# A second attention's turned-block copies, masks and output product

## The chip, the cores and the metric

One core of one Trainium2 chip. The metric is the device time of one execution of the whole program in microseconds. The profile comes from one execution; the engines are called PE (TensorE), DVE (VectorE), ACT (ScalarE), POOL (GpSimd) and SP (the queue that issues DMAs).

## The reference, cut to what matters

The program is two layers of attention and experts on `x` of 8 batches x 512 tokens x 128. The change lies in the causal attention inside the first layer's expert block, the second attention of the program: 16 heads of 64, with rotary embedding, biases and a residual.

```python
q = (xn @ q_w + q_b).reshape(b, s, H, HD).transpose(0, 2, 1, 3)   # H, HD = 16, 64; k and v alike
q = _rope(q, theta); k = _rope(k, theta)
scores = jnp.einsum('bhqd,bhkd->bhqk', q, k) * scale
scores = jnp.where(causal, scores, -jnp.inf)
attn = jax.nn.softmax(scores, axis=-1)
ctx = jnp.einsum('bhqk,bhkd->bhqd', attn, v).transpose(0, 2, 1, 3).reshape(b, s, H * HD)
attn_out = ctx @ o_w + o_b + xn
```

## The kernel before

`attn1` (from L792) writes out each engine's program by hand; engines meet at counted semaphores, and each works its list in order. It goes through 64 pairs of heads (8 batches x 8 pairs, `n`), each in three steps `g = 3n + k` by blocks of 128 queries, so that the causal half of the score matrix is left out (`BLOCKS`): step A (`k = 0`) is query block 3 against 512 keys, step B (`k = 1`) blocks 2 and 0 against 384 and 128 keys, step C (`k = 2`) block 1 against 256. Two score banks `s_ps` are used in turn, so a step's scores (`scores`, L906) wait for the exponentials of two steps before (L911). There is one bank `pt_ps` for turned probabilities, one bank `X` for projections, and one bank `Y` for the product against V and the output product.

A step goes: scores (L914) and mask (L919) on PE; row maxima on DVE (`maxima`, L1018); exponentials with row sums on ACT (`exps`, L1104); reciprocals on DVE (L1025); scaling on POOL (L1076); transposes on PE (`transposes`, L932), which wait for POOL and for the copy of the step before (L927); the copy of the turned blocks to SBUF on ACT (`keep`, L1115). After a pair's three steps PE multiplies with V (`values`, L946), and DVE adds a bias (`biased`, L1032). The mask is a product of bf16 halves in `halfb`: for each query block and head two products (`z` = 0 and 1, 64 rows each) add minus 1e30 above the diagonal; the rows of `z = 1` mask nothing in the first 64 columns.

The three passes of PE's loop, and where its waits lie:

- `k = 0`: scores of C of this pair; the query projection of pair n + 2 (L888); transposes of C of the pair before, which wait for the copy of B (`keep`).
- `k = 1`: scores of A of the next pair, which wait for B's exponentials; `values` of the pair before, which waits for the copy of C; the key projection of pair n + 2; transposes of A.
- `k = 2`: scores of B of the next pair; a value projection (L903); after a batch's last pair `output` (L955); transposes of B.

ACT's loop (L1133 on) per pass: the first block's exponentials of the next step, the copy of the turned blocks of two steps before, the second block's exponentials (step B alone has one), and with `k = 2` the copy of V (`copy_v`, L1123). At a batch's end ACT also copies the output product (`copy_o`, L1128), PE turns it by token (`by_token`, L962), and DVE adds it to the residual (`add`, L1037), which frees `Y` for the next pair's `values` (L942).

Of the kernel before, what the change touches and what calls it, by code (L numbers as in the profile page):

```python
# [15 lines left out]
P = 128  # L16
# [775 lines left out]
def attn1(nc, d, st):  # L792
# [5 lines left out]
    with ExitStack() as ctx:  # L798
# [16 lines left out]
        nmax, den, rden = ([sb(f"{name}{i}", [P, 4]) for i in range(4)] for name in ("nmax", "den", "rden"))  # L815
        e = two("e", [P, 2, NB, S])
        cx = sb("cx", [P, NPAIR, S])
        oT = sb("oT", [P, S])
        w_in = [sem(f"w_in{i}") for i in range(NPAIR)]
        wv_in, wo_in, xT_in = sem("wv_in"), sem("wo_in"), [sem("xT_in0"), sem("xT_in1")]  # L820
        tables_ready, qk_done, qk_read, sw_ready = sem("tables_ready"), sem("qk_done"), sem("qk_read"), sem("sw_ready")
        prod_ready, rot_ready, vp_done, v_ready = sem("prod_ready"), sem("rot_ready"), sem("vp_done"), sem("v_ready")
        s_done, max_ready, exp_done, rden_ready = sem("s_done"), sem("max_ready"), sem("exp_done"), sem("rden_ready")
        p_ready, pT_done, e_ready = sem("p_ready"), sem("pT_done"), sem("e_ready")
        ctx_done, cx_ready, o_done, oT_ready = sem("ctx_done"), sem("cx_ready"), sem("o_done"), sem("oT_ready")
        y_done, acc_ready = sem("y_done"), sem("acc_ready")
        x0_cleared, route_in, filled = sem("x0_cleared"), sem("route_in"), sem("filled")
        rc = st["rc"]
        block = ctx.enter_context(nc.Block())
# [2 lines left out]
        def width(i):  # L832
            return (i + 1) * P
# [37 lines left out]
        @block.tensor  # L871
        def _(pe):
            def project(n, c):

                b, k = n // NPAIR, n % NPAIR
                if c == 0:
                    pe.wait_ge(w_in[k], 16)
                    pe.wait_ge(xT_in[b % 2], 16 * (b // 2) + 16)
                    if n == 1:
                        pe.wait_ge(v_ready, NB)  # L880
                    elif n == 2:
                        pe.wait_ge(qk_read, 4)
                    elif n > 2:
                        pe.wait_ge(v_ready, min(NB + n - 2, 2 * B * NB))
                        pe.wait_ge(qk_read, 2 * n)
                else:
                    pe.wait_ge(qk_read, 2 * n + 1)
                nc.tensor.matmul(X[:, :], w[:, k, c * P:(c + 1) * P], xT[b % 2][:, :], start=True, stop=True)\  # L888
                    .then_inc(qk_done, 1)

            def project_v(i):

                group, t = i // NB, i % NB
                b, half = group // 2, group % 2
                if i == 0:
                    pe.wait_ge(wv_in, 16)
                    pe.wait_ge(qk_read, 2)
                elif i < NB:
                    pe.wait_ge(v_ready, i)
                else:  # L900
                    pe.wait_ge(xT_in[b % 2], 16 * (b // 2) + 16)
                    pe.wait_ge(qk_read, 2 * (i - NB + 3))
                nc.tensor.matmul(X[:, :], xT[b % 2][:, t * P:(t + 1) * P], wv[:, half * 512:(half + 1) * 512],  # L903
                                 start=True, stop=True).then_inc(vp_done, 1)

            def scores(g):  # L906

                n, out = g // 3, s_ps[g % 2]
                s = n % 2
                pe.wait_ge(rot_ready, 2 * n + 2)  # L910
                after(pe, exp_done, g - 1)  # L911
                for at, (i, c) in enumerate(BLOCKS[g % 3]):
                    for h, hh in enumerate(halves):
                        nc.tensor.matmul(out[:, h, c:c + width(i)], qT[s][hh, i * P:(i + 1) * P], kT[s][hh, 0:width(i)],  # L914
                                         start=(at == 0), stop=False, skip_group_check=True)
                for i, c in BLOCKS[g % 3]:
                    for z in range(2):
                        for h, hh in enumerate(halves):
                            last = nc.tensor.matmul(out[:, h, c + i * P:c + width(i)], st["halfb"][hh, 0, z, :],  # L919
                                                    st["halfb"][hh, 1, z, :], start=False, stop=z == 1,  # L920
                                                    skip_group_check=True)
                last.then_inc(s_done, 1)

            def transposes(g):

                pe.wait_ge(p_ready, g + 1)
                after(pe, e_ready, g)  # L927
                for i, c in BLOCKS[g % 3]:
                    for h in range(2):
                        for j in range(i + 1):  # L930
                            at = slice(c + j * P, c + (j + 1) * P)
                            last = nc.tensor.transpose(pt_ps[:, h, at], p[g % 4][:, h, at], st["ident"][:, :])  # L932
                last.then_inc(pT_done, 1)

            def values(n):

                k, s = n % NPAIR, (n // 4) % 2
                pe.wait_ge(e_ready, 3 * n + 3)
                pe.wait_ge(v_ready, NB * (n // 4) + NB)
                after(pe, cx_ready, n)  # L940
                if k == 0:
                    after(pe, acc_ready, n // NPAIR)  # L942
                for j in range(NB):
                    for h, hh in enumerate(halves):
                        at = (n % 4) * P + h * D1
                        last = nc.tensor.matmul(Y[hh, j * P:S], v_[s][:, j, at:at + D1], e[n % 2][:, h, j, j * P:S],  # L946
                                                start=(j == 0), stop=(j == NB - 1), skip_group_check=True)
                last.then_inc(ctx_done, 1)

            def output(b):  # L950

                pe.wait_ge(wo_in, 16)
                pe.wait_ge(cx_ready, NPAIR * (b + 1))
                for k in range(NPAIR):
                    last = nc.tensor.matmul(Y[:, :], wo[:, k, 0:P], cx[:, k, :], start=(k == 0), stop=(k == NPAIR - 1))  # L955
                last.then_inc(o_done, 1)

            def by_token(b):

                pe.wait_ge(oT_ready, b + 1)  # L960
                for t in range(NB):
                    last = nc.tensor.transpose(Y[:, t * P:(t + 1) * P], oT[:, t * P:(t + 1) * P], st["ident"][:, :])  # L962
                last.then_inc(y_done, 1)

            project(0, 0)
            project(0, 1)
            for i in range(NB):
                project_v(i)
            project(1, 0)
            scores(0)  # L970
            project(1, 1)
            scores(1)
            for g in range(steps + 4):
                n, k = g // 3, g % 3
                if g + 2 < steps:
                    scores(g + 2)
                if k == 0:
                    if n + 2 < n_pairs:
                        project(n + 2, 0)
                    if n >= NPAIR + 1 and n % NPAIR == 1:  # L980
                        by_token(n // NPAIR - 1)
                elif k == 1:
                    if 1 <= n <= n_pairs:
                        values(n - 1)
                    if n + 2 < n_pairs:
                        project(n + 2, 1)
                else:
                    if n + NB < 2 * B * NB:
                        project_v(n + NB)
                    if n >= NPAIR and n % NPAIR == 0:  # L990
                        output(n // NPAIR - 1)
                if 1 <= g <= steps:
                    transposes(g - 1)

        @block.vector
        def _(v):
# [35 lines left out]
                nc.vector.tensor_scalar(cx[:, k, :], Y[:, :], wo[:, k, P:P + 1], None, ALU.add).then_inc(cx_ready, 1)  # L1032

            def add(b):
                v.wait_ge(y_done, b + 1)
                at = st["acc"][:, b * NB:(b + 1) * NB, :]
                nc.vector.tensor_tensor(at, at, Y[:, :].rearrange("p (t d) -> p t d", d=P), ALU.add).then_inc(acc_ready, 1)  # L1037

# [6 lines left out]
            for g in range(steps + 4):  # L1045
                n, k = g // 3, g % 3
                if g < steps:
                    reciprocals(g)
                if g + 2 < steps:
                    maxima(g + 2)  # L1050
                if k == 0:
                    if n + 2 < n_pairs:
                        rotate(n + 2, 0)
                    if n >= NPAIR + 1 and n % NPAIR == 1:
                        add(n // NPAIR - 1)
                elif k == 1:
                    if 1 <= n <= n_pairs:
                        biased(n - 1)
# [34 lines left out]
        def _(a):  # L1093
# [28 lines left out]
                after(a, ctx_done, 4 * (group - 1))  # L1122
                nc.scalar.copy(v_[group % 2][:, t, :], X[:, :]).then_inc(v_ready, 1)  # L1123

            def copy_o(b):
                a.wait_ge(o_done, b + 1)
                after(a, y_done, b)
                nc.scalar.copy(oT[:, :], Y[:, :]).then_inc(oT_ready, 1)  # L1128

            for i in range(NB):  # L1130
                copy_v(i)
            exps(0, 0)
            for g in range(steps + 4):  # L1133
                n, k = g // 3, g % 3
                if g + 1 < steps:
                    exps(g + 1, 0)
                if 2 <= g <= steps + 1:
                    keep(g - 2)
                if g + 1 < steps:
                    exps(g + 1, 1)  # L1140
                if k == 2 and n + NB < 2 * B * NB:
                    copy_v(n + NB)
                if k == 2 and n >= NPAIR and n % NPAIR == 0:
                    copy_o(n // NPAIR - 1)


def route(nc, d, st):
# [2150 lines left out]
```

## Time and profile before

| | |
|---|---|
| Time, median of 3 runs (lowest, highest) | 2813.31 us (2807.66, 2823.85) |
| Span of the profiled execution | 2813.9 us |
| Second attention within it | from about 490 to 1322 us |
| Busy over the span: PE, DVE, ACT, POOL | 2130.0, 1809.8, 1188.4, 1000.5 us |
| DMA | 253.25 MB, mean 90 GB/s |

The profile is read in three steps. A windows view gives each engine's busy time in a stretch. The order of time of one engine then shows its work piece by piece: start, duration, what it writes and reads, how often in a row, and in brackets the idle time before it with what ended it. PE's products run into one another: a shown duration includes the time until the last result is there, so distances between starts tell what the engine needs. Last, the order of time of another engine tells what a late start waited for.

### The profile page before, as it was taken

The numbers are of one execution on the slowest core, as the hardware profiler recorded it, in microseconds if no ns is written. First come the engines' busy times: TensorE is split into PE (matmuls) and PEld (weight loads), VectorE is DVE, ScalarE is ACT, GpSimd is POOL, SyncE is SP. The second block draws the span as 40 slices with busy tenths as digits, with TensorE's granted clock in tenths as the row PEclk, the third lists the DMA queues.
The fourth block names the chain that finished last, engine by engine and source line by source line (L and its number), as shares of the span: only waits on it lengthen the run. The fifth ranks groups of instructions, "written<-read, shape, count | busy, mean of one in ns | idle before, by whom it ended". The sixth has DMA issues, their size and how long they took to land. (4 is left out here: it accounts for less than half of the span.)

```text
span 2813.9 us, 44220 instructions
## 1 busy us (share of the span) xinstructions
PE 2130.0 (76%) x15617; PEld 1369.8 (49%) x15617; DVE 1809.8 (64%) x3589; ACT 1188.4 (42%) x2623; POOL 1000.5 (36%) x1227
## 2 busy tenths in 40 slices
PE   5488888899999999997756823768966638759990
PEld 3244444455555555554435712436754524438880
DVE  8788876667667666763744444897976649933333
ACT  3266656456556555654312322441023325533330
POOL 4612120455555555552573474000000016733330
PEclk8699999899999999998558955895555557869995
DMA  3312120943144140000116833234332211225543
GB/s 114 107 25 45 26 47 14 254 154 112 58 154 154 35 135 5 1 1 1 34 52 207 251 90 85 64 90 136 90 112 66 64 47 36 48 80 184 183 149 93
DMA packets 223076, 253.25 MB, mean 90 GB/s; under 512 B 80134, under 2 KB 202154, under 8 KB 221514
## 3 DMA queue, kind: packets, MB, share of 16 engines
q1 hardware_dynamic: 188170, 201.69, 24.4%
q0 software_dynamic: 15008, 34.31, 4.2%
q10 hardware_dynamic: 19680, 14.42, 1.6%
q8 instruction: 127, 2.08, 0.3%
q14 instruction: 91, 0.75, 0.1%
HBM read 193.03 MB, written 125.41 MB: 113 GB/s over the span
## 5 line engine op out<-in xcount | busy, mean ns | idle before, releaser
L1104 ACT ACTIVATE a_p<-a_s_ps,a_nmax 128x512 f32<-128x512 f32 (+3 forms) x512 | 267.3, 548 | 98.1 <-DVE a_nmax L1018 98.1
L1018 DVE TENSOR_REDUCE a_nmax<-a_s_ps 128x2 f32<-128x1024 f32 (+3 forms) x256 | 204.9, 822 | 138.4 <-PE a_s_ps L919 133.2
L1076 POOL TENSOR_SCALAR a_p<-a_p,a_rden 128x512 f32<-128x512 f32 (+3 forms) x512 | 263.8, 535 | 13.2 <-DVE a_rden L1025 13.1
L696 DVE TENSOR_REDUCE a_shift<-a_s_ps 128x2 f32<-128x1024 f32 (+3 forms) x256 | 202.2, 820 | 52.8 <-PE a_s_ps L603 50.8
L1115 ACT COPY a_e<-a_pt_ps 128x1024 f32<-128x1024 f32 (+3 forms) x256 | 174.8, 715 | 110.1 <-PE a_pt_ps L932 110.1
L761 ACT ACTIVATE a_e<-a_s_ps 128x1024 f32<-128x1024 f32 (+1 forms) x192 | 166.2, 885 | 108.1 <-PE a_s_ps L603 107.9
L932 PEld LDWEIGHTS a_pt_ps<-ident,a_p 128*128 128x128 f32 x1280 | 146.5, 141 | 126.6 <-issue 66.3
L914 PE MATMUL a_s_ps<-a_kT,a_qT 64*128 64x512 f32 (+3 forms) x1024 | 191.5, 470 | 7.3 <-ACT a_p L1104 2.5
L932 PE MATMUL a_pt_ps<-ident,a_p 128*128 128x128 f32 x1280 | 173.0, 274 | 17.6 <-ACT a_e L1115 17.6
L3105 DVE TENSOR_TENSOR f_act<-f_silu,f_gu 128x256 f32<-128x256 f32 x156 | 65.8, 422 | 168.9 <-ACT f_silu L3084 168.7
L1069 POOL TENSOR_TENSOR a_qT<-a_t 128x512 f32<-128x512 f32 x64 | 81.3, 1271 | 230.8 <-DVE a_t L1011 166.0
L946 PE MATMUL a_y_ps<-a_e,a_v 128*64 128x512 f32 (+3 forms) x1024 | 155.6, 447 | 9.8 <-DVE acc L1037 4.7
L888 PE MATMUL a_x_ps<-a_xT,a_w 128*128 128x512 f32 x256 | 146.8, 656 | 7.2 <-DMA a_xT<-xfT_d 4.8
L1069 POOL TENSOR_TENSOR a_kT<-a_t 128x512 f32<-128x512 f32 x64 | 81.0, 1266 | 164.6 <-DVE a_t L1011 164.6
L2983 POOL DMA_INDIRECT y_d<-f_yr,f_xr x78 | 75.0, 961 | 181.1 <-DVE f_yr L3098 169.2
L3084 ACT ACTIVATE f_silu<-f_gu 128x256 f32<-128x256 f32 x156 | 60.1, 385 | 155.4 <-PE f_gu L3047 154.5
L1193 POOL DMA_INDIRECT x_d<-r_an,r_slot x96 | 95.1, 990 | 83.4 <-DVE r_slot L1261 54.4
L603 PE MATMUL a_s_ps<-halfb 64*128 64x128 bf16 x2048 | 123.8, 224 | 0.0
L2194 POOL MEMSET c_inv<- 128x4096 f32 x1 | 3.5, 3512 | 313.5 <-POOLq L82 313.5
L1104 ACT ACTIVATION_READ_ACCUMULATOR a_p<-a_s_ps,a_nmax 128x1 f32 x512 | 114.6, 224 | 0.0
L914 PEld LDWEIGHTS a_s_ps<-a_kT,a_qT 64*128 64x128 f32 x1024 | 84.9, 186 | 61.1 <-issue 44.6
L946 PEld LDWEIGHTS a_y_ps<-a_e,a_v 128*64 128x64 f32 x1024 | 70.5, 139 | 90.5 <-issue 59.2
(501 smaller groups left out, 5175.5 us busy)
## 6 DMA issues: line engine op xcount, KB each, us to landing
f_w<-in_wgud SPq DMA_DIRECT2D x39, 768.0 KB, 4.4
l_band<-in_fir_long SPq DMA_DIRECT2D x16, 768.0 KB, 4.5
x_w<-in_w POOLq DMA_DIRECT2D x78, 128.5 KB, 3.8
x_xr<-x_d SPq DMA_DIRECT2D x78, 128.0 KB, 3.9
y_d<-x_yr ACTq DMA_DIRECT2D x78, 128.0 KB, 3.9
parts_d<-p_parts SPq DMA_DIRECT2D x16, 384.0 KB, 2.5
a_qs<-parts_d SPq DMA_DIRECT2D x96, 64.0 KB
a_ks<-parts_d SPq DMA_DIRECT2D x96, 64.0 KB
```

Source lines behind the costliest of these rows:

```text
L603: last = nc.tensor.matmul(out[:, h, at:at + P], st["halfb"][hh, 0, z, :], st["halfb"][hh, kind, z, :], start=False, stop=z == 1, skip_grou ...
L696: last = nc.vector.tensor_reduce(shift[n % 2][:, i, :], bank_of("q", g)[:, :, c:c + (i + 1) * P], AX.X, ALU.max, negate=True)
L761: nc.scalar.activation(e[n % 4][:, :, at:at + w], bank_of("k", g)[:, :, 0:w], ACT.Exp, scale=scale)\
L888: nc.tensor.matmul(X[:, :], w[:, k, c * P:(c + 1) * P], xT[b % 2][:, :], start=True, stop=True)\
L914: nc.tensor.matmul(out[:, h, c:c + width(i)], qT[s][hh, i * P:(i + 1) * P], kT[s][hh, 0:width(i)], start=(at == 0), stop=False, skip_group ...
L932: last = nc.tensor.transpose(pt_ps[:, h, at], p[g % 4][:, h, at], st["ident"][:, :])
L946: last = nc.tensor.matmul(Y[hh, j * P:S], v_[s][:, j, at:at + D1], e[n % 2][:, h, j, j * P:S], start=(j == 0), stop=(j == NB - 1), skip_gr ...
L1018: last = nc.vector.tensor_reduce(nmax[g % 4][:, 2 * at:2 * at + 2], s_ps[g % 2][:, :, c:c + width(i)], AX.X, ALU.max, negate=True)
L1069: nc.gpsimd.tensor_tensor(dst[:, :], t1[c][:, :], t2[c][:, :], ALU.add).then_inc(rot_ready, 1)
L1076: last = nc.gpsimd.tensor_scalar(piece, piece, rden[g % 4][:, 2 * at + h:2 * at + h + 1], 1.0, ALU.mult, ALU.mult)
L1104: last = nc.scalar.activation(p[g % 4][:, h, c:c + width(i)], s_ps[g % 2][:, h, c:c + width(i)], ACT.Exp, bias=nmax[g % 4][:, col], accum_ ...
L1115: last = nc.scalar.copy(e[n % 2][:, :, 0:i + 1, i * P:(i + 1) * P], pt_ps[:, :, c:c + width(i)].rearrange("p h (j q) -> p h j q", q=P))
```

## The change

- ACT: in the passes `k = 0` and `k = 1` the copy of the turned blocks (`keep`) stands ahead of the exponentials of the next step; with `k = 2` it stays behind the first block's.
- The mask product with `z = 1` covers the last 64 of its block's 128 columns alone.
- `output` makes the product with tokens on the partitions: per block of 128 tokens eight products with `cx` as weights and `wo` as the moving operand, 128 columns each, in place of eight of 512 columns. `copy_o`, `by_token` and the tile `oT` go; `add` reads the product directly and stands ahead of `maxima(g + 2)`.

```diff
@@ scores
-  last = nc.tensor.matmul(out[:, h, c + i * P:c + width(i)], st["halfb"][hh, 0, z, :],
-                          st["halfb"][hh, 1, z, :], start=False, stop=z == 1,
+  last = nc.tensor.matmul(out[:, h, c + i * P + z * D1:c + width(i)], st["halfb"][hh, 0, z, :],
+                          st["halfb"][hh, 1, z, z * D1:], start=False, stop=z == 1,
...
@@ output
-  for k in range(NPAIR):
-      last = nc.tensor.matmul(Y[:, :], wo[:, k, 0:P], cx[:, k, :], start=(k == 0), stop=(k == NPAIR - 1))
+  for t in range(NB):
+      for k in range(NPAIR):
+          last = nc.tensor.matmul(Y[:, t * P:(t + 1) * P], cx[:, k, t * P:(t + 1) * P], wo[:, k, 0:P],
+                                  start=(k == 0), stop=(k == NPAIR - 1))
   last.then_inc(o_done, 1)
-
-def by_token(b):
-    pe.wait_ge(oT_ready, b + 1)
-    for t in range(NB):
-        last = nc.tensor.transpose(Y[:, t * P:(t + 1) * P], oT[:, t * P:(t + 1) * P], st["ident"][:, :])
-    last.then_inc(y_done, 1)
...
@@ add
-  v.wait_ge(y_done, b + 1)
+  v.wait_ge(o_done, b + 1)
@@ loop of the vector engine
   if g < steps:
       reciprocals(g)
+  if k == 0 and n >= NPAIR + 1 and n % NPAIR == 1:
+      add(n // NPAIR - 1)
   if g + 2 < steps:
       maxima(g + 2)
   if k == 0:
       if n + 2 < n_pairs:
           rotate(n + 2, 0)
-      if n >= NPAIR + 1 and n % NPAIR == 1:
-          add(n // NPAIR - 1)
@@ loop of the scalar engine
+  if k < 2 and 2 <= g <= steps + 1:
+      keep(g - 2)
   if g + 1 < steps:
       exps(g + 1, 0)
-  if 2 <= g <= steps + 1:
+  if k == 2 and 2 <= g <= steps + 1:
       keep(g - 2)
   if g + 1 < steps:
       exps(g + 1, 1)
   if k == 2 and n + NB < 2 * B * NB:
       copy_v(n + NB)
-  if k == 2 and n >= NPAIR and n % NPAIR == 0:
-      copy_o(n // NPAIR - 1)
```

## Rows read from the trace of the kernel before

**Rows 1.** Windows: us, busy (instructions) by engine, clock, DMA share, GB/s.
```profile
core 0: us, PE busy (x) PEld busy (x) DVE busy (x) ACT busy (x) POOL busy (x), PEclk, DMA share, GB/s
600.00:700.00 100.00, 96.90 (x620) 53.90 (x616) 66.66 (x132) 58.75 (x170) 53.08 (x81) 1.00 0.32 109
```

**Rows 2.** PE in order of time, one pair: start, us, line, out<-in, count, [idle].
```profile
705.42 1.12 PE L903 MATMUL a_x_ps<-a_wv,a_xT 128*128 128x512 f32 x2
706.38 1.04 PE L932 MATMUL a_pt_ps<-ident,a_p 128*128 128x128 f32 x8
707.35 0.70 PE L914 MATMUL a_s_ps<-a_kT,a_qT 64*128 64x256 f32 x4
707.89 0.28 PE L919 MATMUL a_s_ps<-halfb 64*128 64x128 bf16 x4
708.09 1.13 PE L888 MATMUL a_x_ps<-a_xT,a_w 128*128 128x512 f32 x2
709.42 0.63 PE L932 MATMUL a_pt_ps<-ident,a_p 128*128 128x128 f32 x4 [0.20 <-ACT a_e L1115]
710.13 1.13 PE L914 MATMUL a_s_ps<-a_kT,a_qT 64*128 64x512 f32 x4
711.06 0.31 PE L919 MATMUL a_s_ps<-halfb 64*128 64x128 bf16 x4
711.42 2.37 PE L946 MATMUL a_y_ps<-a_e,a_v 128*64 128x512 f32 x16
...
716.95 1.12 PE L903 MATMUL a_x_ps<-a_wv,a_xT 128*128 128x512 f32 x2
```

**Rows 3.** PE in order of time at the batch end that follows.
```profile
717.91 7.03 PE L955 MATMUL a_y_ps<-a_cx,a_wo 128*128 128x512 f32 x16
724.78 1.04 PE L932 MATMUL a_pt_ps<-ident,a_p 128*128 128x128 f32 x8
...
730.43 1.08 PE L946 MATMUL a_y_ps<-a_e,a_v 128*64 128x512 f32 x4 [0.67 <-DVE acc L1037]
```

**Rows 4.** ACT in order of time, the pair of rows 2.
```profile
706.58 0.59 ACT L1123 COPY a_v<-a_x_ps 128x512 f32<-128x512 f32 x1 [1.33 <-PE a_x_ps L903]
707.07 0.59 ACT L1104 ACTIVATE a_p<-a_s_ps,a_nmax 128x384 f32<-128x384 f32 x1
...
708.19 1.08 ACT L1115 COPY a_e<-a_pt_ps 128x768 f32<-128x768 f32 x2
709.13 0.41 ACT L1104 ACTIVATE a_p<-a_s_ps,a_nmax 128x128 f32<-128x128 f32 x1
...
709.74 0.24 ACT L1104 ACTIVATION_READ_ACCUMULATOR a_p<-a_s_ps,a_nmax 128x1 f32 x1
...
710.73 0.64 ACT L1115 COPY a_e<-a_pt_ps 128x512 f32<-128x512 f32 x1
...
715.76 1.01 ACT L1115 COPY a_e<-a_pt_ps 128x1024 f32<-128x1024 f32 x1 [1.65 <-PE a_pt_ps L932]
```

**Rows 5.** PE in order of time, second layer's experts.
```profile
2602.24 1.95 PE L3055 MATMUL f_y<-f_w,f_act 128*128 128x128 f32 x16
2604.02 0.60 PE L3046 MATMUL f_gu<-f_xT,f_w 128*128 128x256 f32 x2
```

**Rows 6.** ACT and DVE in order of time, after the last output product.
```profile
1319.71 0.59 ACT L1128 COPY a_oT<-a_y_ps 128x512 f32<-128x512 f32 x1 [11.93 <-PE a_y_ps L955]
...
1321.04 0.69 DVE L1037 TENSOR_TENSOR acc<-acc,a_y_ps 128x512 f32<-128x512 f32 x1 [8.62 <-PE a_y_ps L962]
```

**Rows 7.** PE's weight loads in order of time.
```profile
717.91 0.19 PEld L955 LDWEIGHTS a_y_ps<-a_cx,a_wo 128*128 128x128 f32 x1 [0.24 <-issue]
```

**Rows 8.** PE in order of time at the tail, and windows there.
```profile
1284.03 0.63 PE L932 MATMUL a_pt_ps<-ident,a_p 128*128 128x128 f32 x4 [1.94 <-ACT a_e L1115]
1284.74 2.08 PE L914 MATMUL a_s_ps<-a_kT,a_qT 64*128 64x512 f32 x4
...
1270.00:1275.00 5.00, 3.98 (x25) 1.97 (x26) 3.51 (x10) 4.30 (x15) 3.53 (x6) 1.00 0.00 2
1285.00:1288.00 3.00, 3.00 (x12) 1.04 (x13) 0.93 (x1) 0.98 (x4) 1.74 (x4) 0.50 0.00 0
```

More of the change, by code:

```diff
@@ L817, in attn1 @@
         cx = sb("cx", [P, NPAIR, S])
-        oT = sb("oT", [P, S])
         w_in = [sem(f"w_in{i}") for i in range(NPAIR)]
@@ L824, in attn1 @@
         p_ready, pT_done, e_ready = sem("p_ready"), sem("pT_done"), sem("e_ready")
-        ctx_done, cx_ready, o_done, oT_ready = sem("ctx_done"), sem("cx_ready"), sem("o_done"), sem("oT_ready")
-        y_done, acc_ready = sem("y_done"), sem("acc_ready")
+        acc_ready = sem("acc_ready")
+        ctx_done, cx_ready, o_done = sem("ctx_done"), sem("cx_ready"), sem("o_done")
         x0_cleared, route_in, filled = sem("x0_cleared"), sem("route_in"), sem("filled")
@@ L979, in _ @@
                         project(n + 2, 0)
-                    if n >= NPAIR + 1 and n % NPAIR == 1:
-                        by_token(n // NPAIR - 1)
                 elif k == 1:
@@ L1053, in _ @@
                         rotate(n + 2, 0)
-                    if n >= NPAIR + 1 and n % NPAIR == 1:
-                        add(n // NPAIR - 1)
                 elif k == 1:
@@ L1123, in copy_v @@
                 nc.scalar.copy(v_[group % 2][:, t, :], X[:, :]).then_inc(v_ready, 1)
[L1125 to L1128, printed above, removed]
             for i in range(NB):
```

## Prediction

> **What bounds the kernel now.** The windows view shows that in the second attention TensorE (PE) is busy 97% of the time, ScalarE (ACT) 59% and VectorE 67%, at a granted clock of 1.00 [rows 1]. So PE's own order of time comes first, and in it the reader looks for distances longer than the same work needs elsewhere. One pair of heads takes 11.53 us: from the value projection at 705.42 to the next at 716.95 [rows 2]. Of the distances between the first starts of the 64 products against V, which 711.42 and 730.43 stand for, 52 are 11.52 to 11.53 us, 7 are 19.0 (a batch ends there, as between these two) and 4 at the tail lie between 9.9 and 12.2 [rows 2, 3].
>
> Undisturbed work, start to start [rows 2]: a projection 0.96 (705.42 to 706.38), eight transposes 0.97 (706.38 to 707.35), so four some 0.53; the scores of step C with four mask products 0.74 (707.35 to 708.09); the scores of step A 0.93, and 0.20 for masks (707.89 to 708.09). Against this three starts are late. C's transposes start at 709.42; the projection ahead of them would have let them go at 709.05: 0.37 late, and PE's row names the copy L1115 as releaser. The scores of A start at 710.13 instead of 709.95: 0.18. The product against V starts at 711.42 instead of 711.26: 0.16. Together 0.71 us a pair.
>
> ScalarE's order tells what each waits for [rows 4]. The copy of B's turned blocks starts at 708.19 and ends at 709.27, 0.15 ahead of 709.42. B's last exponential ends at 709.98, 0.15 ahead of 710.13; that score bank may be overwritten only then. The copy of C ends at 711.37, 0.05 ahead of 711.42. From 706.58 to 711.37 ScalarE has no gap: copy of V, exponentials, copy B, exponentials, copy C. So this run of ScalarE, not PE, sets the end of that half of the pair.
>
> **The copies moved ahead.** Nothing is added or removed; the order of one stretch changes. Count from the value projection's start (705.42 is 0). B's eight transposes run from 0.96; their last result is there at 2.00 (706.38 + 1.04), and ScalarE starts 0.04 after such a result, as its copy of V does (PE ends at 706.54, ACT starts at 706.58) [rows 2, 4]. Before, ScalarE used the time until then for B's first exponentials; now it idles from 1.65 (707.07) and copies at 2.04. Then:
> - copy B takes 0.94 to the next instruction (708.19 to 709.13), so B's exponentials start at 2.98; its signal goes out 1.08 after 2.04, at 3.12;
> - PE is free for C's transposes at 0.96 + 0.97 + 0.74 + 0.96 = 3.63: no wait, a gain of 0.37;
> - the 384-wide exponentials take 1.12 (707.07 to 708.19), the 128-wide 0.85 to the end of the last accumulator read (709.13 to 709.98): the bank is free at 4.95, and PE's scores of A start 0.15 later, at 5.10. PE could have started at 3.63 + 0.53 = 4.16, so it waits 0.94 here, where it waited 0.18;
> - copy C follows at 4.95 at the latest, 0.64 long, done at 5.59, and is no longer last: the product against V follows the scores, 0.93 + 0.20 later, at 6.23. Before it stood at 6.00.
>
> So two waits go and the third grows past their sum: +0.23 us a pair. Queued behind the moved copy of B on ScalarE are both exponential groups of B; behind them come PE's scores, VectorE's maximum and A's exponentials. These shift by up to 0.35 and have room: before its copy of A ScalarE idles 1.65 us until PE's transposes [rows 4]. The second half of the pair (711.42 to 716.95, 5.53 us) holds no PE wait.
>
> **Half-width masks.** Per pair four blocks have one mask product (both heads side by side) cut from 128 to 64 columns. Four products take 0.20, so one side-by-side pair of 128 columns 0.05 [rows 2]; half the columns save 0.027 at most, and nothing if the load of weights or the issue sets the distance. A loss is excluded: the same instructions move fewer columns. Three of the four lie on the path (A's one, B's two; C's is under ScalarE's run), so 0 to 0.08 us a pair. I take the middle, 0.04, as no row is nearer to either end. The Trainium skill, "TensorE: Matmul & The Clock Gate", section Back-to-back issue gap, puts a 64-column product at the floor of starts of about 25 ns against 56 for 128 columns; by that the three would save some 0.09 us a pair, an estimate that makes the sum about +5 us.
>
> Net +0.19 us (0.15 to 0.23) for 52 pairs: **+9.9 us** (7.8 to 12.0).
>
> **Output product by token.** Before, 16 products of 512 columns take 724.78 - 717.91 = 6.87 us [rows 3]. Now there are 64 of 128 columns, with a new 128-column load each. The nearest row is the expert product L3055, same shape and type: 16 take 2604.02 - 2602.24 = 1.78 us, 0.111 each [rows 5]. 64 x 0.111 = 7.12, so +0.25 us per batch. The copy on ScalarE and four transposes on PE go; before, that copy stood ahead of B's exponentials, and the product against V waited 0.67 us for VectorE's add. From B's transposes to that product it was 730.43 - 724.78 = 5.65 [rows 3]; now it is as in any pair, 6.23 - 0.96 - 0.01 = 5.26: -0.39. With the masks of the other half (-0.03) a batch end changes by -0.17 us, 7 of them by **-1.2**. The add moves in front of a maximum in VectorE's queue; its 0.69 us [rows 6] lies under the transposes and scores (0.97 + 0.74) for which this maximum waits anyway, so it costs nothing, and 0.69 us a batch if that cover were gone. After the last batch nothing hides: the add can start where the copy started, 1319.71 in place of 1321.04 [rows 6], less the 0.25: **-1.1**.
>
> Sum: 9.9 - 1.2 - 1.1 = +7.6, about +8 us, with some 2 us either way for the four distances of the tail. The profiled execution's span is 2813.9 and the median of three runs 2813.3 (2807.7 to 2823.9), so they agree and the sum is put on the median: 2821 us. Other stages don't change.
>
> **Rivals.**
> 1. *Exposed weight loads, slower.* All 64 loads of the output product could stand in the open, load and product in turn. One such load shows 0.19 us [rows 7] beside a step of 0.111: 64 x 0.19 = 12 us per batch, 97 for eight, giving 2918; with 0.111 exposed, 57 us and 2878. It decides as soon as a step takes over 0.13. Against it: the load at 717.91 starts together with the product that starts there, on the same rows of the array, and sixteen such steps went through in 1.78 us [rows 3, 5, 7]. 4%. The Trainium skill, same page, section The mechanism, states the rule behind this rival: a load overlaps running products only where the row groups differ; here the trace differs from it.
> 2. *Clock, slower.* PE will idle 0.94 us in one piece per pair. At the tail it idled 1.94 before 1284.03; after that the granted clock was 0.50 and four score products took 2.08 us, not the 1.13 of 710.13. With an idle piece of 0.9 in 1270 to 1275 (PE busy 3.98 of 5.00) it stayed at 1.00 [rows 2, 8]. The new pair looks like the latter. If every pair fell, 52 x 0.95 = 49 us for the scores alone: 2870 or more. 4%.
> 3. *The exponentials don't decide, faster.* If the scores of A found their bank free (ScalarE some 0.9 us quicker than these rows), the 0.71 us would go: 52 x 0.71 = 37, with the batch ends 2774; half of it gives 2794. For it: the first wait does go. Against it: ScalarE works in order, and 2.98 + 1.12 + 0.85 is made of measured rows. 9%.
> 4. *Same mechanism, larger*: no mask gain and the tail against us, +14 us or more: 16%.
>
> **How the numbers follow.** The measurement can tell some 0.5% (14 us) from no change. The forecast within 14 us either way: 67%. Faster by more: rival 3, 9%. Slower by more: rivals 1, 2 and 4, 24%. The range 2806 to 2838 takes the forecast with the spread of the runs and rival 4; left out are rivals 1 to 3, 17%.
>
> **What would show it.** In PE's order of time after: C's transposes start right after the projection, the scores of A wait near 0.94 us for ScalarE's exponentials, the product against V doesn't wait, 11.72 us a pair. On ScalarE the copy of B starts 0.04 after B's transposes with some 0.4 us idle ahead of it. The output product takes 7.1 us per batch, and the distance at batch ends is near 18.84. The prediction is wrong if A's scores start less than 0.2 us after C's transposes end, if a step of the output product takes over 0.13 us, or if the granted clock falls between 600 and 1200 us.

## The result and the profile after

The changed kernel takes 2818.1 us (median of 20 runs, 2812.7 to 2825.0) against 2813.2 for the kernel before (20 runs, 2807.4 to 2823.9): a ratio of 1.0019, with 95% between 1.0011 and 1.0027. That is 4.9 us slower, within the 0.5% called no change ahead, and in the forecast direction. The two profiled executions have the same span, 2813.9 us, so single executions say nothing of 5 us; the stage is therefore read part by part.

PE in order of time, changed kernel, one pair and the batch end that follows (lines are numbered one to a few lower than before; L913 is the scores, L945 the product against V). It answers to [rows 2, 3]:

```profile
708.30 1.12 PE L902 MATMUL a_x_ps<-a_wv,a_xT 128*128 128x512 f32 x2
709.26 1.04 PE L931 MATMUL a_pt_ps<-ident,a_p 128*128 128x128 f32 x8
...
710.94 1.13 PE L887 MATMUL a_x_ps<-a_xT,a_w 128*128 128x512 f32 x2
711.91 0.60 PE L931 MATMUL a_pt_ps<-ident,a_p 128*128 128x128 f32 x4
713.38 1.13 PE L913 MATMUL a_s_ps<-a_kT,a_qT 64*128 64x512 f32 x4 [0.88 <-ACT a_p L1096]
714.32 0.28 PE L918 MATMUL a_s_ps<-halfb 64*128 64x128 bf16 x4
714.53 2.37 PE L945 MATMUL a_y_ps<-a_e,a_v 128*64 128x512 f32 x16
...
720.00 1.12 PE L902 MATMUL a_x_ps<-a_wv,a_xT 128*128 128x512 f32 x2
720.96 7.31 PE L955 MATMUL a_y_ps<-a_wo,a_cx 128*128 128x128 f32 x64
728.10 1.04 PE L931 MATMUL a_pt_ps<-ident,a_p 128*128 128x128 f32 x8
...
733.37 1.94 PE L945 MATMUL a_y_ps<-a_e,a_v 128*64 128x512 f32 x10
```

The reader is to see three things. C's transposes start at 711.91, right behind the projection: the first wait of [rows 2] is gone. The scores of A come 5.08 us after the value projection (713.38 - 708.30; before 4.71) and have ScalarE's exponentials as releaser: 0.94 lie between the free start (711.91 + 0.53) and 713.38. The product against V follows at 6.23 without a wait. A pair takes 11.70 us (708.30 to 720.00), in all 52 places; the seven batch ends take 18.84 (733.37 - 714.53), before 19.0. The 64 output products take 728.10 - 720.96 = 7.14 us, 0.112 each.

ACT in order of time, changed kernel, the same pair and the next; it answers to [rows 4]:

```profile
709.46 0.59 ACT L1115 COPY a_v<-a_x_ps 128x512 f32<-128x512 f32 x1 [1.28 <-PE a_x_ps L902]
710.33 1.07 ACT L1107 COPY a_e<-a_pt_ps 128x768 f32<-128x768 f32 x2 [0.28 <-PE a_pt_ps L931]
711.29 0.60 ACT L1096 ACTIVATE a_p<-a_s_ps,a_nmax 128x384 f32<-128x384 f32 x1
...
713.01 0.23 ACT L1096 ACTIVATION_READ_ACCUMULATOR a_p<-a_s_ps,a_nmax 128x1 f32 x1
713.10 0.61 ACT L1107 COPY a_e<-a_pt_ps 128x512 f32<-128x512 f32 x1
...
721.16 0.58 ACT L1115 COPY a_v<-a_x_ps 128x512 f32<-128x512 f32 x1 [1.28 <-PE a_x_ps L902]
729.18 1.07 ACT L1107 COPY a_e<-a_pt_ps 128x768 f32<-128x768 f32 x2 [7.43 <-PE a_pt_ps L931]
```

Copy B waits for the transposes (710.33 is 2.03 after the projection), B's exponentials follow and end at 713.24, and the scores start 0.14 later. At a batch end the same copy holds ScalarE for 7.43 us under the output product.

From the first product against V to the end of the last add the stage takes 790.7 us in the trace of before and 792.4 after. The parts: 52 pairs x (11.70 - 11.525) = +9.1; 7 batch ends x -0.165 = -1.2; the four distances of the tail, 11.31 + 12.23 + 10.97 + 9.91 = 44.4 before and 10.79 + 10.79 + 9.13 + 8.21 = 38.9 after, = -5.5; after the last product against V, 13.9 and 13.1, = -0.8. That is +1.6. Ahead of the first product against V the stage took 1.4 us more (42.6 and 44.0). The first pair already has the new order there, and from 514 to 516 us the granted clock was 0.50 in this trace and 1.00 in that of before, so this part is not the edits' alone. The tail holds stretches at a low granted clock too; what is left of -5.5 without them is worked out below.

PE in order of time at the tail, changed kernel, against [rows 8]:

```profile
1290.82 0.66 PE L931 MATMUL a_pt_ps<-ident,a_p 128*128 128x128 f32 x4 [0.54 <-POOL a_p L1068]
1292.65 1.13 PE L913 MATMUL a_s_ps<-a_kT,a_qT 64*128 64x512 f32 x4 [1.17 <-ACT a_p L1096]
```

The windows view of the same place:

```profile
1290.00:1295.00 5.00, 3.29 (x24) 1.59 (x22) 1.97 (x3) 3.90 (x15) 3.94 (x8) 1.00 0.00 0
```

Where the kernel before idled 1.94 us ahead of C's transposes and then ran at a granted clock of 0.50, this one idles 0.54 ahead of them and 1.17 ahead of the scores of A, and stays at 1.00.

### The profile page after: what moved, and what is told of

It reads as the page before. It is cut to its first block and busy times, and to the rows that moved or that the text cites. A ratio compares the mean times of both kernels' runs of the same rounds, so it can differ in the third digit from the quotient of the medians.

```text
span 2813.9 us, 44909 instructions
## 1 busy us (share of the span) xinstructions
PE 2095.6 (74%) x15969; PEld 1393.9 (50%) x15969; DVE 1810.5 (64%) x3589; ACT 1188.4 (42%) x2615; POOL 999.1 (36%) x1227
## 3 DMA queue, kind: packets, MB, share of 16 engines
q8 instruction: 130, 2.13, 0.3%
## 5 line engine op out<-in xcount | busy, mean ns | idle before, releaser
L913 PE MATMUL a_s_ps<-a_kT,a_qT 64*128 64x512 f32 (+3 forms) x1024 | 191.1, 469 | 57.0 <-ACT a_p L1096 57.0
L945 PE MATMUL a_y_ps<-a_e,a_v 128*64 128x512 f32 (+3 forms) x1024 | 153.7, 443 | 2.3 <-ACT a_e L1107 2.3
L913 PEld LDWEIGHTS a_s_ps<-a_kT,a_qT 64*128 64x128 f32 x1024 | 84.8, 186 | 111.4 <-issue 93.4
L945 PEld LDWEIGHTS a_y_ps<-a_e,a_v 128*64 128x64 f32 x1024 | 68.3, 137 | 77.4 <-issue 60.7
```

## Experiments

The theory: in the old order ScalarE's run from the copy of V to the copy of C sets half a pair; the copy of B moved ahead ties that run to PE's transposes and makes it end later for the scores, while the copy of C moved ahead and the other two parts gain. The rivals: the output product's 64 weight loads cost, or ScalarE's load as such sets the pair. Ratios are against the kernel before on the same chip, with 95% intervals.

**One part at a time.** Order alone:

```diff
 # the kernel before, loop of the scalar engine
+if k < 2 and 2 <= g <= steps + 1:
+    keep(g - 2)
 if g + 1 < steps:
     exps(g + 1, 0)
-if 2 <= g <= steps + 1:
+if k == 2 and 2 <= g <= steps + 1:
     keep(g - 2)
```

> The kernel before with the moved copies alone. Theory (copies ahead of the exponentials make the score bank free later): a pair takes 11.76 us instead of 11.53 (+0.23, no mask gain), a batch end stays near 19.0 because the product against V waits for VectorE's add there anyway; 52 pairs give +12, the four distances of the tail give back about 5 as in the changed kernel, so +7 us, ratio 1.0025. Rival (the loss comes from the output product's 64 weight loads, the order is free or gains): a pair at 11.53 or less, ratio at most 1.000.

Measured: 1.0032 (1.0022 to 1.0043), 2825.7 us. A pair takes 11.78, a batch end 19.0, the tail 40.8. PE in order of time, this kernel:

```profile
709.67 1.12 PE L903 MATMUL a_x_ps<-a_wv,a_xT 128*128 128x512 f32 x2
...
713.30 0.60 PE L932 MATMUL a_pt_ps<-ident,a_p 128*128 128x128 f32 x4
714.76 1.13 PE L914 MATMUL a_s_ps<-a_kT,a_qT 64*128 64x512 f32 x4 [0.86 <-ACT a_p L1104]
...
715.93 2.37 PE L946 MATMUL a_y_ps<-a_e,a_v 128*64 128x512 f32 x16
...
721.45 1.12 PE L903 MATMUL a_x_ps<-a_wv,a_xT 128*128 128x512 f32 x2
```

The scores of A start 5.09 after the projection and the product against V 6.26, as in the changed kernel: the slowdown is the order's, without masks or output product.

Masks alone:

```diff
-out[:, h, c + i * P:c + width(i)] ... st["halfb"][hh, 1, z, :]
+out[:, h, c + i * P + z * D1:c + width(i)] ... st["halfb"][hh, 1, z, z * D1:]
```

> The kernel before with the half-width masks alone. Theory: the first half of a pair is set by ScalarE's run, so only the two narrow pairs of step B in the second half count, 0.025 us each: a pair at 11.48, in all -3 us, ratio 0.999. Rival (all four narrow products count wherever they stand): 11.42 a pair, -6 us, ratio 0.998.

Measured: 0.9978 (0.9968 to 0.9987), 2811.0 us. A pair takes 11.47, 0.055 less: the theory's number of products on the path, at the upper bound each. B's eight mask products now take 0.27 us and not the 0.32 between 705.10 and 705.42 of the trace before. PE in order of time, first the kernel before, then this kernel:

```profile
705.10 0.39 PE L919 MATMUL a_s_ps<-halfb 64*128 64x128 bf16 x8
```

```profile
704.67 0.34 PE L919 MATMUL a_s_ps<-halfb 64*128 64x128 bf16 x8
704.94 1.12 PE L903 MATMUL a_x_ps<-a_wv,a_xT 128*128 128x512 f32 x2
```

The ratio is the rival's (0.998), and the theory's 0.999 lies just outside the interval; the pair in the trace, 11.47 against 11.48 and 11.42, decides for the theory. Pairs and batch ends (18.92) explain 52 x 0.055 + 7 x 0.08 = 3.4 of the 5.8 us; where the rest comes from is not shown. In the new order (11.78 to 11.70) the same edit gives 0.08, as three products then lie on the path.

Output product by token alone, with the add ahead of the maximum:

```diff
-for k in range(NPAIR):
-    nc.tensor.matmul(Y[:, :], wo[:, k, 0:P], cx[:, k, :], ...)
+for t in range(NB):
+    for k in range(NPAIR):
+        nc.tensor.matmul(Y[:, t * P:(t + 1) * P], cx[:, k, t * P:(t + 1) * P], wo[:, k, 0:P], ...)
...
-copy_o(n // NPAIR - 1)
-by_token(n // NPAIR - 1)
```

> The kernel before with the output product by token alone (add moved, copy and transposes gone). Theory: the 64 products take 7.14 us instead of 6.87, but ScalarE no longer waits for the output and does step B's first exponentials under it, so from B's transposes to the product against V it takes 4.3 us in place of 5.65: a batch end at 17.9 instead of 19.0, with the end of the stage -9 us, ratio 0.997; other pairs stay at 11.53. Rival (64 loads cost): a batch end over 19.0, ratio 1.001 or more.

Measured: 0.9966 (0.9953 to 0.9978), 2806.9 us. Pairs stay at 11.52, batch ends take 18.0. ACT in order of time, this kernel:

```profile
716.57 0.59 ACT L1096 ACTIVATE a_p<-a_s_ps,a_nmax 128x384 f32<-128x384 f32 x1
717.14 0.59 ACT L1096 ACTIVATE a_p<-a_s_ps,a_nmax 128x384 f32<-128x384 f32 x1
724.11 1.07 ACT L1107 COPY a_e<-a_pt_ps 128x768 f32<-128x768 f32 x2 [6.29 <-PE a_pt_ps L931]
```

Both 384-wide exponentials are done before the output product is; in the changed kernel (729.18 above) they come behind the copy that waits for it. So the three parts do not add up: 0.32 - 0.22 - 0.34 makes -0.24%, and together they measure +0.19%. Of these 12 us the batch ends explain 7 x 0.84 = 5.9 (18.84 against 18.0); the rest is not shown, and each interval is some 3 us wide to either side.

**The lost gain of the batch ends.** The changed kernel with the old order in the passes right after an output product:

```diff
-if k < 2 and 2 <= g <= steps + 1:
+early = k < 2 and not (k == 0 and n > NPAIR and n % NPAIR == 1)
+if early and 2 <= g <= steps + 1:
     keep(g - 2)
...
-if k == 2 and 2 <= g <= steps + 1:
+if not early and 2 <= g <= steps + 1:
     keep(g - 2)
```

> The changed kernel, but in the seven passes right after an output product step B's first exponentials stand ahead of the copy of B again. Theory (the moved copy of B makes ScalarE idle through the output product, so the gain of the output product by token is lost): a batch end at 17.9 instead of 18.84, other pairs at 11.70; 7 x -0.94 = -6.6 us, ratio 0.9995. Rival (the loss at batch ends lies in the 64 products or VectorE's add): a batch end stays at 18.84, ratio 1.002.

Measured: 0.9989 (0.9979 to 0.9998), 2812.0 us; batch ends at 17.90, other pairs at 11.70 to 11.71. PE in order of time, this kernel:

```profile
716.02 2.37 PE L945 MATMUL a_y_ps<-a_e,a_v 128*64 128x512 f32 x16
...
722.46 7.31 PE L955 MATMUL a_y_ps<-a_wo,a_cx 128*128 128x128 f32 x64
...
733.92 2.27 PE L945 MATMUL a_y_ps<-a_e,a_v 128*64 128x512 f32 x14
```

The output product takes the same 7.14 (B's transposes start at 729.60); what it hides is what changed.

**One copy at a time.** The changed kernel with the copy ahead for step C alone:

```diff
-if k < 2 and 2 <= g <= steps + 1:
+if k == 1 and 2 <= g <= steps + 1:
     keep(g - 2)
...
-if k == 2 and 2 <= g <= steps + 1:
+if k != 1 and 2 <= g <= steps + 1:
     keep(g - 2)
```

> The changed kernel, but the copy stands ahead of the exponentials only in the pass with k = 1 (the copy of step C), and between them with k = 0 and k = 2. Theory: the copy of B moved ahead is the part that costs; the copy of C moved ahead takes away the third wait: scores of A at 4.71 after the value projection, product against V at 5.82, a pair at 11.29, a batch end near 17.9; 52 x -0.24, 7 x -1.1 and the end -1 make -22 us, ratio 0.992. Rival (it is not the copy of B, or other waits take over): no faster than the kernel before.

Measured: 0.9921 (0.9909 to 0.9933), 2793.7 us; a pair takes 11.32, a batch end 17.90. With the copy ahead for step B alone:

```diff
-if k < 2 and 2 <= g <= steps + 1:
+if k == 0 and 2 <= g <= steps + 1:
     keep(g - 2)
...
-if k == 2 and 2 <= g <= steps + 1:
+if k != 0 and 2 <= g <= steps + 1:
     keep(g - 2)
```

> The changed kernel with only the copy of step B ahead of the exponentials (k = 0); the copy of step C stands behind step C's exponentials again. Theory (the copy of B moved costs, the copy of C moved gains): the scores of A wait as in the changed kernel, and then the product against V waits for the copy of C as well, 6.38 after the value projection in place of 6.23: a pair at 11.85, ratio 1.005. Rival (moving the copy of C costs too): a pair at 11.70 or less, ratio at most 1.002.

Measured: 1.0066 (1.0049 to 1.0083), 2832.8 us; a pair takes 11.85. PE in order of time, first of the kernel with C's copy ahead, then of that with B's:

```profile
705.15 1.12 PE L887 MATMUL a_x_ps<-a_xT,a_w 128*128 128x512 f32 x2
706.50 0.63 PE L931 MATMUL a_pt_ps<-ident,a_p 128*128 128x128 f32 x4 [0.23 <-ACT a_e L1107]
707.22 1.13 PE L913 MATMUL a_s_ps<-a_kT,a_qT 64*128 64x512 f32 x4
708.15 0.28 PE L918 MATMUL a_s_ps<-halfb 64*128 64x128 bf16 x4
708.36 2.37 PE L945 MATMUL a_y_ps<-a_e,a_v 128*64 128x512 f32 x16
```

```profile
711.74 1.12 PE L902 MATMUL a_x_ps<-a_wv,a_xT 128*128 128x512 f32 x2
...
716.83 1.13 PE L913 MATMUL a_s_ps<-a_kT,a_qT 64*128 64x512 f32 x4 [0.88 <-ACT a_p L1096]
717.76 0.28 PE L918 MATMUL a_s_ps<-halfb 64*128 64x128 bf16 x4
718.12 2.37 PE L945 MATMUL a_y_ps<-a_e,a_v 128*64 128x512 f32 x16
...
723.60 1.13 PE L902 MATMUL a_x_ps<-a_wv,a_xT 128*128 128x512 f32 x2
```

With C's copy ahead the product against V follows the masks 0.21 later, with C's copy behind 0.36 (717.76 to 718.12). So the copy of C gains 0.15 us a pair (11.85 to 11.70), and the copy of B costs 0.38 (11.70 against 11.32). The kernel with the masks alone has both copies behind and takes 11.47: from there C's copy gains the same 0.15 (to 11.32) and B's costs the same 0.38 (to 11.85), so the two effects add. Of the second ratio's 18.6 us (13.8 to 23.4) the pairs give 52 x 0.32 = 17.

**ScalarE's load or the chain.** The changed kernel with the copy of V on VectorE, behind its maxima with `k == 2`:

```diff
+nc.vector.tensor_copy(v_[group % 2][:, t, :], X[:, :]).then_inc(v_ready, 1)
...
-if k == 2 and n + NB < 2 * B * NB:
-    copy_v(n + NB)   # scalar engine
```

> The changed kernel with the copy of V (0.48 us a pair on ScalarE) done by VectorE. Theory (in the changed order the chain runs from the transposes of B over the copy and the exponentials to the scores of A, and ScalarE stands idle ahead of it): a pair stays at 11.70, ratio 1.002. Rival (ScalarE's load as such sets the pair): up to 0.48 less a pair, 11.2 to 11.5, ratio 0.998 or less.

Measured: 1.0008 (0.9998 to 1.0019), 2817.3 us; a pair stays at 11.70. ACT in order of time, this kernel:

```profile
709.36 1.07 ACT L1115 COPY a_e<-a_pt_ps 128x768 f32<-128x768 f32 x2 [2.15 <-PE a_pt_ps L931]
```

The time taken off became idle time ahead of copy B (2.15 us). ScalarE's load is not the bound; the chain from the transposes is.

**A version that beats both.** Masks and output product as changed, C's copy ahead alone (B's too in the last three pairs), the copy of V on VectorE by the edit just shown:

```diff
-if k < 2 and 2 <= g <= steps + 1:
+early = k == 1 or k == 0 and n > n_pairs - NB
+if early and 2 <= g <= steps + 1:
     keep(g - 2)
...
-if k == 2 and 2 <= g <= steps + 1:
+if not early and 2 <= g <= steps + 1:
     keep(g - 2)
```

> Masks and output product of the changed kernel, the copy ahead of the exponentials with k = 1 alone (in the last three pairs with k = 0 as well), and the copy of V on VectorE. Theory (in this order ScalarE's run from the value projection on sets the scores of A, so what is taken off its front counts): step B's exponentials start at 1.44 instead of 1.65 after the value projection, a pair at 11.13 instead of 11.32, a batch end near 17.9; 52 x -0.40, 7 x -1.1, the end -1 and the tail -4 make -33 us, ratio 0.988. Rival (VectorE's maxima come late behind the added copy): a pair at 11.32 or more, ratio 0.992 or more.

Measured: 0.9879 (0.9863 to 0.9896), 2782.2 us; a pair takes 11.10, a batch end 17.90. ACT in order of time, then the windows view, this kernel:

```profile
703.89 0.58 ACT L1104 ACTIVATE a_p<-a_s_ps,a_nmax 128x384 f32<-128x384 f32 x1 [1.55 <-DVE a_nmax L1010]
```

```profile
600.00:700.00 100.00, 99.31 (x684) 59.11 (x683) 73.79 (x143) 58.20 (x171) 55.49 (x85) 1.00 0.37 123
```

Here the copy of V counts (11.32 to 11.10 a pair), as B's exponentials wait for VectorE's maximum and for no copy; PE is busy 99.3%, before 96.9 [rows 1].

**The tail.** The changed kernel with the old order in the last three pairs, and then the kernel before with the new order there alone:

```diff
-if k < 2 and 2 <= g <= steps + 1:
+early = k < 2 and n <= n_pairs - NB
+if early and 2 <= g <= steps + 1:
     keep(g - 2)
...
-if k == 2 and 2 <= g <= steps + 1:
+if not early and 2 <= g <= steps + 1:
     keep(g - 2)
```

```diff
+early = k < 2 and n > n_pairs - NB
+if early and 2 <= g <= steps + 1:
+    keep(g - 2)
 if g + 1 < steps:
     exps(g + 1, 0)
-if 2 <= g <= steps + 1:
+if not early and 2 <= g <= steps + 1:
     keep(g - 2)
```

> The changed kernel with the old order of copies and exponentials in the last three pairs alone (n from 61). Theory (without value projections the moved copies gain at the tail, which the prediction held at nothing): the last four distances add up to 43 to 44.5 us as before the change, in place of 38.9; +4 to +5 us, ratio to the kernel before 1.0035. Rival (the tail's gain is the clock's accident, not the order's): they stay at 39 to 41, ratio 1.002.

> The kernel before with the moved copies in the last three pairs alone. Theory: other pairs at 11.53, batch ends at 19.0, the last four distances add up to 39 to 41 us in place of 44.4; -4 us, ratio 0.9985. Rival (no gain of the order at the tail): 43 to 44.5, ratio 1.000.

Measured: 1.0028 (1.0016 to 1.0040) with a tail of 42.7 us (11.26, 11.25, 10.35, 9.88), and 0.9983 (0.9972 to 0.9995) with 39.2 (10.88, 10.87, 9.18, 8.22). The first tail lies below the theory's 43 to 44.5 and above the rival's 39 to 41, so both have a share in it. The tail falls by 44.4 - 39.2 = 5.2 us in the one kernel and by 42.7 - 38.9 = 3.8 in the other, where the order loses 0.23 a pair ahead of it. Not all of this is the order.

PE in order of time at the start of the fourth distance, first the kernel before, then the kernel with the output product by token alone, both with the old order:

```profile
1297.92 4.06 PE L946 MATMUL a_y_ps<-a_e,a_v 128*64 128x512 f32 x16 [1.38 <-ACT a_e L1115]
```

```profile
1289.57 2.38 PE L945 MATMUL a_y_ps<-a_e,a_v 128*64 128x512 f32 x16 [1.38 <-ACT a_e L1107]
```

The same wait stands ahead of both; the granted clock was 0.57 from 1298 to 1302 us in the first and 1.00 in the second, and the distances are 9.91 and 8.21. With the new order it is 8.21 to 8.22 at 1.00 as well, so the order gains nothing in the fourth distance. In the other three, at a clock of 1.00 throughout, the old order takes 11.26, 11.25 and 10.35 (the first run above), the changed kernel 10.79, 10.79 and 9.13: the order gains 0.47 + 0.46 + 1.22 = 2.1 us. The same sum for the kernel before, with 0.05 for wide masks in each of the three, is 41.2, and 41.2 - 39.2 = 2.0. The rest, 3.2 of the 5.2 and 1.7 of the 3.8, goes with the granted clock. Traces of both orders have such stretches (with the new order that of the order alone, with a second distance of 11.37), so whether the order makes them rarer is not shown. The medians, 4.8 us (1.4 to 7.9) in the second run and about 2.5 us between the first run and the changed kernel, leave both open.

The third of the four distances, PE in order of time, first with the old order there (its fourth distance again starts at a low clock, 4.03 long), then in the changed kernel:

```profile
1302.22 0.63 PE L931 MATMUL a_pt_ps<-ident,a_p 128*128 128x128 f32 x4 [1.97 <-ACT a_e L1107]
1304.22 4.03 PE L945 MATMUL a_y_ps<-a_e,a_v 128*64 128x512 f32 x16 [1.38 <-ACT a_e L1107]
```

```profile
1300.70 0.63 PE L931 MATMUL a_pt_ps<-ident,a_p 128*128 128x128 f32 x4 [0.54 <-ACT a_e L1107]
1302.92 2.38 PE L945 MATMUL a_y_ps<-a_e,a_v 128*64 128x512 f32 x16 [1.59 <-ACT a_e L1107]
```

The waits are 3.35 and 2.13 us, and the distances differ by the same 1.22 (10.35 and 9.13). ScalarE's order with the old order tells why:

```profile
1299.88 0.58 ACT L1096 ACTIVATE a_p<-a_s_ps,a_nmax 128x384 f32<-128x384 f32 x1 [1.55 <-DVE a_nmax L1010]
...
1301.00 1.07 ACT L1107 COPY a_e<-a_pt_ps 128x768 f32<-128x768 f32 x2
```

Without a value projection and a copy of V in between, ScalarE idles 1.55 us for VectorE's maximum, and copy B stands behind the exponentials that wait for it; moved ahead, it has its input before they have theirs.

## Why the prediction was right or wrong

- *The three waits and ScalarE's run as the bound* of the old order: borne out. Each wait goes with its copy in the experiments, and taking the copy of V off that run counts only where the run still sets the pair.
- *Copies moved ahead*: +0.23 us was the working; measured, it is +0.26 with wide masks (11.525 to 11.78) and +0.23 with narrow ones (11.47 to 11.70). Scores at 5.08 stand where the sum put them (5.10). V at 6.23 agrees to the digit in part by luck: the order alone gives 6.26, and the narrow mask, counted elsewhere in the sum, takes 0.03 off. It was one term with two signs inside: B's copy +0.38, C's copy -0.15. The prediction named both effects, but only as one sum.
- *Masks*: the middle of the bounds (0.04 a pair) was too small; the upper end holds, 0.08 on the path of the new order, 0.027 for each narrow pair. The estimate from the Trainium skill's "TensorE: Matmul & The Clock Gate", section Back-to-back issue gap (0.09) was the nearer one. The reading behind the bounds does not come out: the four products in 0.20 us are two side-by-side pairs, not four. Eight take 0.32 in the trace before, so two more pairs add 0.12, and a pair takes 0.06. The two errors, 0.03 in the copies and 0.04 here, lie on opposite sides, so that a pair came out at +0.175 against +0.19.
- *Output product by token*: 7.14 us (7.12 forecast), batch ends 18.84 (18.84 forecast). The rival with exposed weight loads fell: 0.112 a step, below its limit of 0.13. The rule of the Trainium skill's "TensorE: Matmul & The Clock Gate", section The mechanism, that a load overlaps running products only where the row groups differ, does not hold for these loads of all rows: in series, a load of 0.19 and a product could not go at 0.112 a step.
- *After the last batch*: borne out at full clock. The -0.8 of the two traces holds a last product against V at a low clock in both (3.79 and 4.07 us long). Where that product takes 2.37 to 2.38, the end takes 12.5 with the old output product (masks alone) and 11.4 with the new (old order in the passes after an output product): -1.1, as forecast.
- *The tail*: here the step failed. The sum gave it "some 2 us either way" around nothing, with no row behind it. It measured -5.5 in the two traces. Of this the order gives 2.1 at full clock and the narrow masks some 0.15, so a gain at the edge of that allowance, in place of a term around nothing; the other 3.2 or so are stretches at a low granted clock in the trace of before. The rows were at hand: [rows 8] show PE idle 1.94 us behind exactly the copy that moves. The same working as for a pair, done for a pair without a value projection, should have given the sign.
- *Sum*: +7.6 forecast, +1.6 in the parts that it covered in the two traces, +4.9 in the medians. With the tail and the end taken at full clock the parts are 9.1 - 1.2 - 2.3 - 1.1 = +4.5, an estimate from several traces that agrees with the medians (3.1 to 7.6 us). 2821 against 2818.1: the direction and the main term held, and of the 3.1 us between 7.6 and 4.5 the tail's missing term is 2.3 and the smaller loss of a pair 52 x 0.015 = 0.8.
- *Clock and idle rivals*: the granted clock stayed at 1.00 from 518 to 1310 us in the changed kernel, and the exponentials did decide.

## What to carry to other kernels

A producer moved ahead in an in-order queue inherits its own wait: what stands behind it then starts when its input comes, so move only those whose input is there first (here C's copy, not B's), and do it by step rather than for all. Do the sum for the places where the loop's shape differs (batch ends, the tail) with the same rows as for the steady part; there the sign can turn. One part can take away the gain of another: a long product hides other engines' work only if the queue lets that work go ahead of whatever waits for the product.

## What was not expected of the hardware

An idle piece of PE of the same length went with the low clock once and not another time. In the trace before, 1.94 us idle ahead of 1284.03 were followed by a granted clock of 0.50, the lower of its two levels, and 2.08 us for four score products [rows 8]. With the old order at the changed kernel's tail, 1.97 us idle ahead of 1291.87 were followed by 1.13 us for the same four, at a granted clock of 1.00. PE in order of time, then the windows view, that kernel:

```profile
1291.87 0.63 PE L931 MATMUL a_pt_ps<-ident,a_p 128*128 128x128 f32 x4 [1.97 <-POOL a_p L1068]
1292.58 1.13 PE L913 MATMUL a_s_ps<-a_kT,a_qT 64*128 64x512 f32 x4
```

```profile
1290.00:1295.00 5.00, 2.96 (x18) 1.49 (x20) 1.98 (x3) 3.83 (x15) 3.58 (x7) 1.00 0.00 0
```

So the length of one idle piece alone did not decide it; what does was not tried.
